# A scan kernel whose output weight units are all loaded in odd steps, and whose norm rows are loaded one a step

## The edit

The weight units of a pair were loaded two in the even step (slots 13 and 15) and four in the odd one (slots 1, 4, 6, 8), or all six in the odd one in the last steps of a window ("crowded"). Now all six are loaded in the odd step, in slots 1, 3, 5, 7, 9 and 11, or 4, 6, 7, 8, 9 and 11 where it is crowded. The four broadcast rows were loaded one after the other at the end of step 2 and combined in step 4; now one is loaded at the end of each of steps 10 to 13 and they are combined in step 14.

```diff
-                    if q is not None and q % 2 == 0 and n in (13, 15) and not crowded(s):
-                        wo_load(6 + 3 * q + (n - 13) // 2)
-                    if q is not None and q % 2 == 1 and n in (1, 4, 6, 8) and not crowded(s):
-                        wo_load(6 + 3 * (q - 1) + {1: 2, 4: 3, 6: 4, 8: 5}[n])
-                    if q is not None and q % 2 == 1 and n in (3, 4, 5, 7, 8, 9) and crowded(s):
-                        wo_load(6 + 3 * (q - 1) + {3: 0, 4: 1, 5: 2, 7: 3, 8: 4, 9: 5}[n])
+                    turns = (4, 6, 7, 8, 9, 11) if crowded(s) else (1, 3, 5, 7, 9, 11)
+                    if q is not None and q % 2 == 1 and n in turns:
+                        wo_load(6 + 3 * (q - 1) + turns.index(n))
...
-                if s == 2:
-                    for r, dst in enumerate((lng, lnb, scb, rr)):
-                        gpsimd.dma_start(out=dst[:], in_=lnrow[r:r + 1, :].to_broadcast([128, D])).then_inc(qLN, 16)
-                if s == 4:
+                if 10 <= s <= 13:
+                    r = s - 10
+                    gpsimd.dma_start(out=(lng, lnb, scb, rr)[r][:], in_=lnrow[r:r + 1, :].to_broadcast([128, D])).then_inc(qLN, 16)
+                if s == 14:
                     gpsimd.wait_ge(qLN, 16 * 4)
```

## The computation

```python
# per sequence: x is 4096 x 1024; d_inner 2048, 16 states, conv of 4, dt rank 64
xn = layernorm(x)
x_s, z, B_s, C_s, dt = split(xn @ W_in.T)
x_s = silu(causal_conv(x_s, conv_w) + conv_b)
dt = softplus(dt @ W_dt.T + b_dt)
h_t = exp(dt_t * A) * h_(t-1) + dt_t * B_t * x_t       # 2048 channels x 16 states
y = (sum over states of h_t * C_t + x_s * D) * silu(z)
attn = layernorm(xn + y @ W_out.T) * ln_g + ln_b
ffn = (xn @ CB.T) * (SCB / 127) + bias
out = x + attn + ffn
```

## Where the time went without the edit

| | before |
|---|---|
| time, median of 3 | 2698.06 us (2696.86 to 2706.71) |
| the profiled execution's own time | 2713.47 us |
| its span (slowest core) | 2711.9 us |
| VectorE (DVE) busy | 2446.5 us, 90% |
| TensorE (PE) busy | 2225.4 us, 82% |
| ScalarE (ACT) busy | 2066.0 us, 76% |
| GpSimd (POOL) busy | 1744.6 us, 64% |
| moved by DMA | 473.71 MB |

### Profiler output for the unedited kernel

One profiled execution on the slowest core, in us unless ns is written; L12 is line 12 of the kernel. 1 busy time (PEld: TensorE's weight loads), 2 busy tenths in 40 slices (PEclk: granted clock), 3 DMA queues, 4 the chain that ended last, 5 costly groups with the idle time before them and its releaser, 6 DMA issues.

```text
span 2711.9 us, 62130 instructions; the slowest of 8 cores (2680.7 to 2711.9 us)
## 1 busy us (share of the span) xinstructions
PE 2225.4 (82%) x20096; PEld 1451.7 (54%) x20096; DVE 2446.5 (90%) x1546; ACT 2066.0 (76%) x2510; POOL 1744.6 (64%) x1364
## 2 busy tenths in 40 slices
PE   3777877777788888888688888888788889999898
PEld 2545555555455555555455555555455556666543
DVE  3989989999988999999889999999899999999966
ACT  4777877777777888888678878888768787888722
POOL 0755555544866777676887666777797666667642
PEclk9989988999999999999899999999999998878777
DMA  6799999887999999989999999999999999888763
GB/s 139 133 166 173 181 158 156 146 144 153 192 177 182 193 200 187 182 179 190 192 193 189 187 163 193 200 196 187 199 171 170 165 186 187 175 184 179 151 177 112
DMA packets 1112721, 473.71 MB, mean 175 GB/s; under 512 B 1048532, under 2 KB 1048788, under 8 KB 1112216
## 3 DMA queue, kind: packets, MB, share of 16 engines
q1 hardware_dynamic: 1088840, 389.71, 78.5%
q0 software_dynamic: 22416, 75.84, 11.6%
q10 hardware_dynamic: 1152, 4.19, 0.5%
HBM read 207.48 MB, written 57.18 MB: 98 GB/s over the span
## 4 chain that ended last, share of the span: by engine, by line
PE 33%; DVE 16%; issue 14%; DMA 13%; POOL 11%; ACT 9%; SPq 3%; DVEq 0%; ACTq 0%; POOLq 0%
DVE hb L1120 15%; PE pM_t L588 10%; PE pX_b L551 5%; PE pY_t L571 4%; POOL hb L1246 4%; DMA xres<-x 3%; PE pM_t L699 3%; PE pX_a L551 3%; PE pM_t L620 2%; DMA hT_c<-hb 2%; DMA hT_d<-hb 2%; DMA hT_b<-hb 2%; DMA hT_a<-hb 2%; SPq L365 2%; ACT dA_d L947 2%
## 5 line engine op out<-in xcount | busy, mean ns | idle before, releaser
L1246 POOL TENSOR_TENSOR hb<-hb,Cbc 128x1024 bf16<-128x1024 bf16 x256 | 550.2, 2149 | 424.8 <-DVE carry L1127 334.1
L1120 DVE TENSOR_TENSOR_SCAN hb<-dA_a,carry,pX_a 128x1024 bf16<-128x1024 f32 x192 | 446.6, 2326 | 46.2 <-DMA hT_a<-hb 22.3
L1120 DVE TENSOR_TENSOR_SCAN hb<-dA_c,carry,pX_a 128x1024 bf16<-128x1024 f32 x192 | 447.7, 2332 | 39.5 <-PE pX_a L551 16.4
L1120 DVE TENSOR_TENSOR_SCAN hb<-dA_b,carry,pX_b 128x1024 bf16<-128x1024 f32 x192 | 448.4, 2336 | 23.4 <-ACT dA_b L947 9.8
L1120 DVE TENSOR_TENSOR_SCAN hb<-dA_d,carry,pX_b 128x1024 bf16<-128x1024 f32 x192 | 448.1, 2334 | 11.5 <-ACT dA_d L947 9.3
L588 PE MATMUL pM_t<-xnT,wx 128*128 128x512 bf16 x1024 | 285.4, 416 | 10.6 <-DMA xnT<-h_xnT 5.9
L588 PE MATMUL pM_t<-xnT,wz 128*128 128x512 bf16 x1024 | 273.2, 403 | 0.9 <-ACT ff L964 0.9
L551 PE MATMUL pX_b<-BD,dtuT_a 128*128 128x128 bf16 x2048 | 164.6, 226 | 100.6 <-DVE hb L1120 99.5
L551 PE MATMUL pX_b<-BD,dtuT_b 128*128 128x128 bf16 x2048 | 173.8, 234 | 89.2 <-DVE hb L1120 88.4
L551 PE MATMUL pX_a<-BD,dtuT_b 128*128 128x128 bf16 x2048 | 171.3, 232 | 83.5 <-DVE hb L1120 82.1
L551 PEld LDWEIGHTS pX_b<-BD,dtuT_b 128*128 128x128 bf16 x2048 | 135.1, 105 | 153.9 <-issue 148.3
(11 more groups left out here) (292 smaller groups left out, 5557.2 us busy)
## 6 DMA issues: line engine op xcount, KB each, us to landing
wo_a<-h_WoU SPq DMA_DIRECT2D x25, 512.0 KB, 5.0
wo_b<-h_WoU SPq DMA_DIRECT2D x25, 512.0 KB, 4.8
wo_c<-h_WoU SPq DMA_DIRECT2D x25, 512.0 KB, 4.8
wo_d<-h_WoU SPq DMA_DIRECT2D x25, 512.0 KB, 5.0
wo_e<-h_WoU SPq DMA_DIRECT2D x25, 512.0 KB, 4.6
wo_f<-h_WoU SPq DMA_DIRECT2D x25, 512.0 KB, 5.0
ff<-x POOLq DMA_DIRECT2D x24, 512.0 KB, 5.4
wx<-h_Wx SPq DMA_DIRECT2D x48, 256.0 KB, 3.0
```

Of the source, the lines that this page charges most:

```text
L1120: vector.tensor_tensor_scan(out=hb[:, hb_of(g), :], data0=dA[g % NE][:], data1=pXt[g % 2][:], initial=first, op0=ALU.mult, op1=ALU.add).th ...
L1246: gpsimd.tensor_tensor(out=h, in0=h, in1=Cbc[:, k, :], op=ALU.mult).then_inc(gH, 1)
```

## Expected

VectorE, busy for 90% of the span, was taken to bound the kernel where the change acts. From 2698.1 us, 6.5 for the rows and 1.5 for the units were taken off, giving 2690 us, between 2678 and 2702.

## Measured

Change in run time: -0.63%.

| | before | after |
|---|---|---|
| median of 11 runs each | 2705.23 us | 2693.08 us |
| lowest run | 2696.86 us | 2681.99 us |
| profiled execution's own time | 2713.47 us | 2684.49 us |
| VectorE busy, slowest core's span | 2446.5 of 2711.9 us, 90% | 2451.0 of 2682.4 us, 91% |
| ratio | | 0.9937, 95% interval 0.991 to 0.9965 |

The ratio, and the mean spans of cores given further down, leave out executions in which cores 0 to 3 or cores 4 to 7 stood at a lower granted clock (for the mean spans, under 0.93), and the medians do not, so the ratio is the measure. 0.63% of 2705 is 17 us faster, between 9 and 24. The two profiled executions are 29 us apart; in that of before, cores 0 to 3 had a granted clock of 0.90 to 0.91, and after 0.94 to 0.95.

A forecast was written before the change was run, and what follows sets the result against it.

The forecast's parts named there:

- the two terms of the 8 us: Moving the broadcast rows out of step 2 was to save 6.5 us, spreading the weight units 1.5 us.
- The stall behind the four broadcasts goes: After step 2's four broadcast loads, a scan's 8.58 us wait for a transpose should go, less about 1 us.
- Each broadcast costs 0.25 us in its new step: In steps 10 to 13, each single broadcast row may cost 0.25 us, 1 us in all.
- The units save 1 to 2 us: Steps 16 to 63: spreading weight units saves 1 to 2 us of 25.1 us of scan waits for hT_a transposes.
- No late unit: The last unit, issued in slot 11, lands in about 5 us, with four slots of 2.3 us to its use.
- The rival: Full odd steps carry all six units: 24 pairs lose 0.7 us each, 17 in all; slower by over 0.5%: chance 0.08.

## Review

### Why the prediction was right in its direction and too small by half

**The main cause.** The change made the kernel 17 us faster (ratio 0.9937, interval 0.991 to 0.9965), and the greater part comes from the new places of the weight units: with the units alone changed the kernel was 14 us faster (0.9949, interval 0.9923 to 0.9975); with the broadcast rows alone moved 6 us, not told from none (0.9979, interval 0.9947 to 1.0011). No unit is in flight any more when GpSimd's store and load open an odd step, and none is issued just ahead of the transposes of slots 5 and 9. By the mean span of a core, which is less noisy than the slowest core's time, the whole change is worth 17.9 us, the units alone 17.8 and the rows alone 3.9, each with a standard error under 1.5 us. In steps 16 to 62 the waits of VectorE's scans for transposes fell from 38.9 to 17.8 us, and to 18.5 with the units alone.

**The time and its range.** 2690 us was forecast, in a range of 2678 to 2702; the median is 2693.08. That the level fits so well is partly luck: 8 us off 2698 were forecast, and the kernel before ran at 2705.23 when measured beside the change. It is luck as well that the two terms of the 8 us erred in opposite ways: the rows were to give 6.5 us of them and the units 1.5, and the rows gave 3.9 us alone and 0.1 on top of the units, the units 14 to 18. The forecast put 0.67 on a change within 0.5%, and the ratio of 0.9937 lies just beyond that, though its interval reaches into it.

**The stall behind the four broadcasts goes: right.** The prediction took the 8.58 us wait in step 3 from one row and reckoned that it would vanish but for 1 us. Step 3 fell from 46.7 to 39.5 us, 7.2 us, and the wait to 0.82 us. With the rows left in step 2 and the units moved it stayed, 11.0 us on the same core.

**Each broadcast costs 0.25 us in its new step: wrong.** The prediction read the room from a mean DMA share of 0.87 over 50 us. But the load is issued at the end of a step and lands in the first slots of the next, where VectorE waited already: before, the gap between the first two scans of steps 11, 12 and 13 was 4.96, 4.54 and 5.27 us against 2.2 in other steps, and it rose to 6.54, 7.01 and 6.42 us. Three of the broadcasts cost 1.2 to 2.5 us there, not 0.25; the fourth, ahead of step 14, where nothing waited before, cost 0.7. Steps 10 to 15 grew by 8.4 us, and by 12 with the rows alone moved. Steps 2 to 9 gave back 12.7 and 13.6 us, more than the one wait. The net by the steps, 12.7 - 8.4 = 4.3 us and 13.6 - 12 = 1.6 us, is below the 6.5 us forecast. On core 3 after, the second row was issued at 531.35, and in step 12 the second scan waited:

```profile
531.35 0.56 POOL L1413 DMA_DIRECT2D lnb<-lnrow  x1
...
541.18 2.29 DVE L1117 TENSOR_TENSOR_SCAN hb<-dA_b,pX_b 128x1024 bf16<-128x1024 f32 x1 [4.27 <-DMA hT_c<-hb]
```

Before, that scan waited 2.12 us.

**The units save 1 to 2 us: the step that failed.** The prediction said that no bytes were saved, that the odd step was full already, and that the waits for the dearest transposes stood in its first slots, "just where the loads stay". That much was right, and the odd step's mean DMA share was 1.03 before and after. What it missed is that a mean over a step does not say what is in flight when a burst begins. The even step's last unit, issued in slot 15, was still moving in 137 of 144 odd steps when GpSimd issued a store and a load of 512 KB each at their start. In step 51 on core 3 the transpose of slot 0, issued beside them, landed 12.3 us after its issue and scan 4 waited 5.92 us; after the change, with no unit in flight at that point, it landed in 6.7 us and the scan waited 0.23 us. The measured size is 14 us by the runs with the units alone, and 16.6 us in the eighteen odd steps of the traces, plus 4.1 in step 17.

On core 5 the DMA share by slot, averaged over twelve pairs from step 18 to 45, was:

| slot | even 14 | even 15 | odd 0 | odd 1 | odd 2 | odd 3 | odd 5 | odd 13 | odd 14 |
|---|---|---|---|---|---|---|---|---|---|
| before | 1.04 | 1.07 | 1.12 | 0.83 | 0.97 | 1.07 | 1.17 | 0.92 | 0.96 |
| after | 1.07 | 0.69 | 0.23 | 0.45 | 1.00 | 1.16 | 1.33 | 1.21 | 1.16 |

After the change the DMA engines are nearly empty in the odd step's first slot, and fuller than before in slots 5, 13 and 14, where it costs little: the gap before scan 15 of the eighteen odd steps grew by 1.8 us in sum.

Two things work together, and each was tried without the other. With the first two units put back into the even step, the gap before scan 4 (counted from 0) of the eighteen odd steps stayed at 52.7 to 54.6 us, against 47.1 in both kernels without them, even when the odd step's slots 1 and 3 carried no unit at all. With all six in the odd step but in slots 1, 2, 4, 6, 8 and 10, that gap was 47.1 us, but those before scans 9 and 13 were 49.7 and 54.6 us, against 42.2 and 45.8 with slots 1, 3, 5, 7, 9 and 11. Scans 9 and 13 wait for the transposes of slots 5 and 9, which landed 4.4 and 4.6 us after their issue in the change, and 6.3 and 6.5 us with units in slots 4 and 8. Slot 4 also loads projection weights, and slots 3, 7 and 11 issue no transpose of a state; which of the two matters was not parted. Either half kept alone gave at most 5.2 us of the 14.7 us of odd steps that both give; by the mean spans 3.0 to 6.7 of 14.0 us. Why the halves give less apart than together is not shown.

GpSimd's transfers hold up SyncE's though they stand in another queue. In step 51 after the change the transpose that SyncE issued 0.3 us after GpSimd's store, with no unit in flight at that time, still took 6.7 us to land, where the medians of the transposes on that core are 4.0 to 4.6 us; before, with a unit in flight as well, it took 12.3 us. The Trainium skill, "DMA: Bandwidth & Descriptors", section "Issuing engines are not separate DMA queues", says that transfers issued from SyncE, ScalarE and GpSimd run on the same 16 DMA engines and interleave. The trace agrees.

**No late unit: right but for one small wait.** The last unit, issued in slot 11, was forecast to land in about 5 us and to be there for its use in slot 15. It landed within 7.3 us on all cores. TensorE waited for a unit once, in the last step, on five of the eight cores, for 0.3 to 0.7 us. The gap before scan 15 of the eighteen odd steps went from 44.1 to 45.9 us in sum, and that before the next step's first scan from 40.8 to 40.6.

**The rival.** Slower by 0.7 us a pair through a fuller odd step, 2707 us in all, did not come: the odd steps got 0.9 us shorter each (16.6 over 18), and their mean DMA share stayed at 1.03.

### What to carry to other kernels

Before a load is moved, look at what is in flight in the two or three slots around its new place and around the place that it leaves, and at the bursts that other queues issue there; the mean share of a step hides both. A prefetch that is early enough gains nothing by being earlier, and costs what it delays: here two loads of 512 KB issued only four slots later, with the other four moved out of slots 4, 6 and 8, more than halved the waits for transposes. When several placements are compared, the starts of the critical engine's instructions, summed slot by slot, show where each gains and loses when the time of the slowest core cannot rank them; a sum of some 45 us still scatters by up to 3 us from one execution to another, and the mean span over all cores and executions is a check on it.

### What was not expected of the hardware

A transpose of 256 KB that usually holds SyncE's queue for 1.22 us held it for 6.67, 6.97 and 9.04 us when some 2 MB or more of other transfers had just been issued, so one burst delays not one transpose but every issue of that queue behind it. The hold is not the whole delay: a transpose issued in 1.30 us landed after 12.3 us in the same jam. Four broadcasts of 512 KB at once cost 7.2 us in one step; spread over four steps they cost 8.4 us in steps 10 to 15 (12 with the rows alone moved), as three of them fell on a wait that was already there. And the six units cost less when all were asked of the odd step than when two came just ahead of it, at the same mean DMA share of 1.03 in that step.
